# Key and query parts kept once in device memory, repeated by the loads

### What is the reference?

```python
logits = einsum('bhqd,bhkd->bhqk', q_h, k_h) * scale           # text
scores = einsum('bhqd,bhkd->bhqk', q_h, ip_k_h) * scale        # image
text_probs = softmax(einsum('bqc,bkc->bqk', q, k_text) * scale)
sem = einsum('bqc,bnc->bqn', einsum('bqk,bkc->bqc', text_probs, text), ip) * scale
ip_probs = softmax(scores + 0.5 * sem) * spatial_mask
out = (softmax(logits) @ v_text + ip_probs @ v_ip) @ Wout + bout + residual
```

### What was edited?

The two device arrays lose one axis of length 3. Each part is stored once, so a batch has 6 stores of parts in place of 18, and 2 in place of 6 for the queries of layer 1. A load of `ks` repeats the 24 rows of the three parts by a broadcast axis; the load of `qs` becomes three DMAs, one for each query part j, each repeating its 8 rows three times. The counts of the semaphores follow.

```diff
--- before.py
+++ after.py
@@ -79,8 +79,8 @@
 def build(nc, x, xT, ctxT, mask, wk_text, wk_ip, wv_text, wv_ip, wq, wo, bo,
           ident, key_kind, value_ones, first_rows, out):
 
-    k_stack = nc.dram_tensor("k_stack", (LAYERS, B, PARTS, PARTS, D * H, L), BF16, kind="Internal").ap()
-    q_stack = nc.dram_tensor("q_stack", (LAYERS, B, PARTS, PARTS, D * H, S), BF16, kind="Internal").ap()
+    k_stack = nc.dram_tensor("k_stack", (LAYERS, B, PARTS, D * H, L), BF16, kind="Internal").ap()
+    q_stack = nc.dram_tensor("q_stack", (LAYERS, B, PARTS, D * H, S), BF16, kind="Internal").ap()
     sem_q_dram = nc.dram_tensor("sem_q_dram", (B, P, QT, L - T), F32, kind="Internal").ap()
     sem_k_dram = nc.dram_tensor("sem_k_dram", (B, P, 2, L), F32, kind="Internal").ap()
     sem_k32_dram = nc.dram_tensor("sem_k32_dram", (B, P, KC * S), F32, kind="Internal").ap()
@@ -204,13 +204,13 @@
         act_prep = Signal(sem("act_prep"), 18)
         dve_prep = Signal(sem("dve_prep"), 17)
         split_done = Signal(sem("split_done"), len(UNITS))
-        unit_stored = [Signal(sem(f"stored_{u}"), k, 16) for u, k in zip(UNITS, (3, 6, 6, 3))]
+        unit_stored = [Signal(sem(f"stored_{u}"), k, 16) for u, k in zip(UNITS, (1, 2, 2, 1))]
         sem_k_stored = Signal(sem("sem_k_stored"), 1, 16)
         sem_q_stored = Signal(sem("sem_q_stored"), 1, 16)
         sem_k32_stored = Signal(sem("sem_k32_stored"), 1, 16)
         prep_signals = [*ctx_in, *x_in, products, act_prep, dve_prep, split_done, sem_q_stored, sem_k32_stored, sem_k_stored, *unit_stored]
 
-        kq_in = [Signal(sem(f"kq_in{g}"), 2, 16) for g in range(NG)]
+        kq_in = [Signal(sem(f"kq_in{g}"), 1 + PARTS, 16) for g in range(NG)]
         a_ready = Signal(sem("a_ready"), H)
         a_taken = Signal(sem("a_taken"), H)
         m_split = Signal(sem("m_split"), 4 * NG)
@@ -244,7 +244,7 @@
         q1_hi = Signal(sem("q1_hi"), 1)
         q1_rest = Signal(sem("q1_rest"), 1)
         q1_split = Signal(sem("q1_split"), 2)
-        q1_stored = Signal(sem("q1_stored"), 6, 16)
+        q1_stored = Signal(sem("q1_stored"), 2, 16)
         pe_signals = [a_ready, m_turned, s_ready, pv_ready, values_ready, o_turned, y_turned, y_mm, q1_mm, products]
         act_signals = [*([s_copied] if POOLED else []), act_prep, m_row_out, probs_ready, pv_copied, oT_ready, yT_ready, q1_hi]
         dve_signals = [dve_prep, a_taken, s_added, inv_ready, weighed_ready, y_ready, q1_rest]
@@ -340,20 +340,19 @@
                     sp.wait_ge(split_done.sem, split_done.at(b, u + 1))
                     done = unit_stored[u].sem
                     src = parts[u]
-                    for r in range(PARTS):
-                        if name in ("k0", "k1"):
-                            dst = k_stack[int(name[1]), b, r, :, 0:P, :]
-                            sp.dma_start(dst.rearrange("i c k -> c i k"), src).then_inc(done, 16)
-                        elif name == "krem":
-                            for layer in range(LAYERS):
-                                dst = k_stack[layer, b, r, :, P:C, :]
-                                sp.dma_start(dst.rearrange("i c k -> c i k"),
-                                             src[layer * CT:(layer + 1) * CT]).then_inc(done, 16)
-                        else:
-                            dst = q_stack[0, b, :, r, 0:P, :]
-                            sp.dma_start(dst.rearrange("j c k -> c j k"), src[:, :, 0:S]).then_inc(done, 16)
-                            dst = q_stack[0, b, :, r, P:C, :]
-                            sp.dma_start(dst.rearrange("j c k -> c j k"), src[0:CT, :, S:2 * S]).then_inc(done, 16)
+                    if name in ("k0", "k1"):
+                        dst = k_stack[int(name[1]), b, :, 0:P, :]
+                        sp.dma_start(dst.rearrange("i c k -> c i k"), src).then_inc(done, 16)
+                    elif name == "krem":
+                        for layer in range(LAYERS):
+                            dst = k_stack[layer, b, :, P:C, :]
+                            sp.dma_start(dst.rearrange("i c k -> c i k"),
+                                         src[layer * CT:(layer + 1) * CT]).then_inc(done, 16)
+                    else:
+                        dst = q_stack[0, b, :, 0:P, :]
+                        sp.dma_start(dst.rearrange("j c k -> c j k"), src[:, :, 0:S]).then_inc(done, 16)
+                        dst = q_stack[0, b, :, P:C, :]
+                        sp.dma_start(dst.rearrange("j c k -> c j k"), src[0:CT, :, S:2 * S]).then_inc(done, 16)
                 if load_next:
 
                     sp.wait_ge(products.sem, products.at(b, pe_job["k1"]))
@@ -365,10 +364,14 @@
                 sp.dma_start(sem_k32_dram[b], sem_k32_out).then_inc(sem_k32_stored.sem, 16)
 
             def load_kq(layer, b, g):
-                sp.dma_start(ks[0:STACK, g, :, :], k_stack[layer, b].rearrange(
-                    "j i (d h) k -> (j i d) h k", d=D)[:, HG * g:HG * g + HG, :]).then_inc(kq_in[g].sem, 16)
-                sp.dma_start(qs[0:STACK, g, :, :], q_stack[layer, b].rearrange(
-                    "j i (d h) k -> (j i d) h k", d=D)[:, HG * g:HG * g + HG, :]).then_inc(kq_in[g].sem, 16)
+                heads = slice(HG * g, HG * g + HG)
+                sp.dma_start(ks[0:STACK, g, :, :], k_stack[layer, b:b + 1].rearrange(
+                    "a i (d h) k -> a (i d) h k", d=D)[:, :, heads, :].broadcast_to(
+                    (PARTS, PARTS * D, HG, L))).then_inc(kq_in[g].sem, 16)
+                for j in range(PARTS):
+                    sp.dma_start(qs[PARTS * D * j:PARTS * D * (j + 1), g, :, :], q_stack[layer, b, j:j + 1].rearrange(
+                        "a (d h) k -> a d h k", d=D)[:, :, heads, :].broadcast_to(
+                        (PARTS, D, HG, S))).then_inc(kq_in[g].sem, 16)
 
             def load_sem_q(b, slot):
                 sp.dma_start(sem_q[slot], sem_q_dram[b]).then_inc(sem_q_in.sem, 16)
@@ -432,7 +435,7 @@
                         sp.wait_ge(s_ready.sem, s_ready.at(n, HALVES * g))
                         if g == 1 and nxt[0] == 1:
 
-                            sp.wait_ge(q1_stored.sem, q1_stored.at(nxt[1], 6))
+                            sp.wait_ge(q1_stored.sem, q1_stored.at(nxt[1], 2))
                         load_kq(*nxt, g - 1)
                     elif g == 0 and not (edge and n == 0):
                         sp.wait_ge(s_ready.sem, s_ready.at(n, 0))
@@ -453,11 +456,10 @@
                     if g == 4 and q1_here(n, layer):
 
                         sp.wait_ge(q1_split.sem, q1_split.at(n - 1, 2))
-                        for r in range(PARTS):
-                            sp.dma_start(q_stack[1, n - 1, :, r, 0:P, :].rearrange("j c k -> c j k"),
-                                         q_parts[:, :, 0:S]).then_inc(q1_stored.sem, 16)
-                            sp.dma_start(q_stack[1, n - 1, :, r, P:C, :].rearrange("j c k -> c j k"),
-                                         q_parts[0:CT, :, S:2 * S]).then_inc(q1_stored.sem, 16)
+                        sp.dma_start(q_stack[1, n - 1, :, 0:P, :].rearrange("j c k -> c j k"),
+                                     q_parts[:, :, 0:S]).then_inc(q1_stored.sem, 16)
+                        sp.dma_start(q_stack[1, n - 1, :, P:C, :].rearrange("j c k -> c j k"),
+                                     q_parts[0:CT, :, S:2 * S]).then_inc(q1_stored.sem, 16)
 
             def store_y(n, layer):
                 sp.wait_ge(y_ready.sem, y_ready.at(n, 1))
@@ -698,7 +700,7 @@
             def by_query(n, g, i):
 
                 if i == 0:
-                    pe.wait_ge(kq_in[g].sem, kq_in[g].at(n, 2))
+                    pe.wait_ge(kq_in[g].sem, kq_in[g].at(n, 1 + PARTS))
                 j, t = divmod(i, QT)
                 if t == 0:
```

### What does the profiler show before the change?

How to read it: one execution, slowest core, us unless ns; L and a number is a source line. 1 busy time by engine, 2 the same in 40 slices (tenths; PEclk the granted TensorE clock), 3 DMA queues, 4 the chain that set the end, 5 groups by cost and what they waited for, 6 DMA issues and landing times.

```text
span 840.4 us, 18723 instructions
## 1 busy us (share of the span) xinstructions
PE 790.5 (94%) x5952; PEld 432.5 (51%) x5952; DVE 618.9 (74%) x1569; ACT 523.2 (62%) x1099; POOL 311.1 (37%) x789
## 2 busy tenths in 40 slices
PE   5999999779999999999999999999999999999996
PEld 3666766424454555545454545454544545445443
DVE  6444443668888888888888888877778787877871
ACT  2444443336776776777677767676767676776764
POOL 1222222224546454554554464523233232322321
PEclk9999999959999999999999999999999999999998
DMA  8999999943243334243334332323233232332310
GB/s 241 349 309 295 304 313 350 318 167 98 65 134 99 122 88 141 74 123 119 104 101 132 108 99 72 99 66 106 70 90 85 72 87 72 87 87 71 88 29 27
DMA packets 94347, 114.79 MB, mean 137 GB/s; under 512 B 8349, under 2 KB 73885, under 8 KB 94237
## 3 DMA queue, kind: packets, MB, share of 16 engines
q1 hardware_dynamic: 94260, 113.72, 44.9%
HBM read 59.80 MB, written 49.96 MB: 131 GB/s over the span
## 4 chain that ended last, share of the span: by engine, by line
PE 73%; issue 8%; DVE 7%; ACT 4%; SPq 4%; DMA 2%; POOL 0%; ACTq 0%; DVEq 0%; POOLq 0%
PE pv_bank L757 17%; PE by_key L739 16%; PE by_query L706 12%; PE by_query L623 5%; PE by_key L744 5%; ACT probs L943 3%; DVE fused L1083 3%; PE misc L801 2%; PE pv_bank L767 2%; DVE probs L1112 2%; DMA qs<-mrow 2%; PE by_query L634 2%; SPq L350 1%; PE by_query L653 1%; PE by_key L677 1%
## 5 line engine op out<-in xcount | busy, mean ns | idle before, releaser
L943 ACT ACTIVATE probs<-by_key 128x512 f32<-128x512 f32 x440 | 243.5, 590 | 59.0 <-PE by_key L739 54.8
L739 PE MATMUL by_key<-qs,ks 120*128 120x256 bf16 x1280 | 229.4, 276 | 13.8 <-DMA qs<-mrow 5.8
L706 PE MATMUL by_query<-ks,qs 96*128 96x512 bf16 x640 | 212.3, 387 | 7.7 <-DVE mx L1083 6.8
L757 PE MATMUL pv_bank<-probs,vtile 128*32 128x256 f32 x2560 | 179.2, 386 | 6.6 <-issue 5.2
L739 PEld LDWEIGHTS by_key<-qs,ks 120*128 120x128 bf16 x1280 | 98.4, 98 | 160.3 <-issue 69.9
L943 ACT ACTIVATE probs<-probs 128x512 f32<-128x512 f32 x200 | 117.0, 623 | 88.3 <-DVE probs L1112 88.3
L1086 DVE TENSOR_REDUCE mx<-by_query 128x2 f32<-128x870 f32 x160 | 168.9, 1056 | 0.0
L1075 DVE TENSOR_REDUCE mx<-by_query 128x2 f32<-128x154 f32 x320 | 100.8, 315 | 61.2 <-PE by_query L706 57.7
L524 POOL TENSOR_TENSOR weighed<-weighed,mask_sb 128x64 f32<-128x64 f32 x80 | 23.5, 294 | 293.7 <-DVE weighed L1096 293.7
L757 PEld LDWEIGHTS pv_bank<-probs,vtile 128*32 128x32 f32 x2560 | 63.7, 108 | 91.5 <-issue 53.3
L1083 DVE CUSTOM_DVE_ANT_0 fused<-by_query,ctx_sb 128x435 bf16<-128x435 f32 x160 | 92.0, 604 | 0.0
(11 more groups left out here) (120 smaller groups left out, 955.8 us busy)
## 6 DMA issues: line engine op xcount, KB each, us to landing
ks<-k_stack SPq DMA_DIRECT2D x80, 288.0 KB
k_stack<-probs SPq DMA_DIRECT2D x48, 384.0 KB, 4.6
qs<-q_stack SPq DMA_DIRECT2D x80, 144.0 KB
sem_k_dram<-probs SPq DMA_DIRECT2D x16, 512.0 KB, 4.7
sem_k<-sem_k_dram SPq DMA_DIRECT2D x12, 512.0 KB, 5.0
k_stack<-probs SPq DMA_DIRECT2D x48, 96.0 KB, 3.3
q_stack<-probs SPq DMA_DIRECT2D x24, 192.0 KB, 2.3
q_stack<-q_parts SPq DMA_DIRECT2D x24, 192.0 KB, 3.2
```

Source lines behind the costliest of these rows:

```text
L706: mm = pe.matmul(by_query_bank[j % 2][:, t, :], qs[0:MROW, g, j, t * P:(t + 1) * P], ks[0:MROW, g, j, :], start=True, stop=True)
L739: mm = pe.matmul(o[:, c * S:(c + 1) * S], ks[0:KROWS, g, j, k * P:(k + 1) * P], qs[0:KROWS, g, j, :], start=(not here or c == 0), stop=not ...
L757: mm = pe.matmul(pv_bank[VW * j:VW * (j + 1), 0:S], vtile[:, g, c, j, :], probs[:, (HG * g + j) % RING, c * S:(c + 1) * S], start=(c == 0) ...
L943: act.activation(place, src, ACT.Exp, scale=SCALE).then_inc(probs_ready.sem, 1)
```

### What were the times without the change?

| what | before |
| --- | --- |
| median time | 839.74 us |
| profiled execution, its span | 842.15 us, 840.4 us |
| TensorE busy | 790.5 us, 94% of the span |
| VectorE, ScalarE, GpSimd busy | 618.9, 523.2, 311.1 us |
| TensorE in 100 to 120 us (first stage) | busy 20.00 of 20.00 us; DMA share 0.95 |
| TensorE in 160 to 180 us (between the stages) | busy 10.96 of 20.00 us; granted clock 0.65 |
| start of a batch's `by_query` matmul of line 653 | 90.78 us, then 109.38 us: 18.60 us for a batch |
| DMA share in 240 to 500 us and 500 to 840 us | 0.39 and 0.28 |
| DMA issue, `ks<-k_stack` and `qs<-q_stack` | 80 each, 288.0 and 144.0 KB |
| DMA issue, parts stored to `k_stack` | 48 of 384.0 KB and 48 of 96.0 KB |
| DMA issue, parts stored to `q_stack`, first stage | 24 of 192.0 KB and 24 of 48.0 KB |
| DMA issue, parts stored to `q_stack`, second stage | 24 of 192.0 KB and 24 of 48.0 KB |

### Did it help?

The edit cost 0.78% of the run time.

The changed kernel took 848.41 us, the median of 4 runs (846.49 to 849.85), against 840.81 us before: a ratio of 1.0078 (95% interval 1.0061 to 1.0094). It became slower, by 7.6 us. The profiled execution took 846.49 us with a span of 844.7 us; that is the fastest of its four, and the profiled one of before (842.15 us) was among the slower of its kind, so the two traces differ by 4.3 us and it is these 4.3 us that they can explain.

A forecast was written before the change was run, and what follows sets the result against it. TensorE was taken to bound most of the first stage and all behind the handover. Gains of 1.5 + 2.3 + 0.8 = 4.6 us gave a forecast of 835.2 us, range 831.5 to 838.6.

The forecast's parts named there:

- The first stage: Before the handover, TensorE is full at 18.60 us a batch, so 12 fewer stores a batch buy nothing.
- The last batch: End of the first stage: ScalarE's buffer is free in time, so TensorE's products of line 661 come 1.5 us earlier.
- SyncE's backlog of stores: At the handover, twelve issues fewer take SyncE off the path, 2.3 us; the copy into `qs` lands 0.8 us sooner.
- the handover: From first maxima in `mrow`, through their copy into `qs`, to first `by_key`; with the last batch, 4.6 us forecast won.
- The two further issues on SyncE: In each group: about half a microsecond to one, well within SyncE's waits for `mrow` of 5.7 us each.
- The step that failed: Behind the handover: loads are called for two groups ahead of use, so a slower landing should be hidden, costing nothing.
- The term for the time behind the handover: After the first `by_key` TensorE bounds the kernel; further issues and slower loads add nothing to the sum.
- The way to the other side: In 80 groups, issues and repeated rows delay copies 0.12 us: 9.6 us less 4.6, ending 844.7; slower by over 0.3%: 0.07.

### Why was the prediction wrong?

The forecast was 835.2 us, faster by 4.6 us; measured were 848.4 us, slower by 7.6. The main cause is that each new load has an axis of 3 first, so three DMA engines carry all 432 KB of a group in place of 12. The loads of a group then take 8.8 us in layer 1 where they took 4.3, longer than the group itself (an item of five groups took 35.4 us, 7.1 for a group), and the next group's small copy of the maxima, whose work is spread over 12 engines, is held back on a few of them. In layer 1 it lands after 3.00 us on average in place of 2.30, TensorE's matmuls wait 10.1 us for it in place of 0.7 (from 540 us on), and layer 1 becomes 11.1 us longer. With the parts still stored once but the axes ordered so that 8 to 12 engines carry each load, the kernel took 835.42 us; with three copies of the parts and every load left on three engines, layer 1 was again 10.2 us longer. No trace names the engines; that the copies wait behind the loads on the very same three is inferred from these runs and from the copies' completions, of which the ninth came 0.1 us later and the last 0.7.

- The first stage was said to be paced by TensorE, so that fewer stores buy nothing in its steady part. Right: TensorE stays at 20.00 of 20.00 us from 20 to 160 us, while the DMA share from 60 to 80 us falls from 0.92 to 0.49.
- The last batch was to come 1.5 us earlier, as a store no longer holds ScalarE's buffer. Right in its effect: the last batch's products came 18.59 us after those of the batch before, in place of 20.11, and the first maxima are ready at 168.70 in place of 170.72, 2.0 us. The buffer was not free in time, though: ScalarE still waited 2.12 us for it in place of 3.43, short enough to keep TensorE full.
- SyncE's backlog of stores was to leave the path, 2.3 us, and the copy to land 0.8 us sooner. Right, with the second too small, an estimate that no row stood behind: the copy is issued 0.02 us after `mrow`, and takes 2.38 us in place of 3.91, 1.5 us less. Together 5.9 us were won at the handover, against 4.6 forecast. With the loads spread over 8 to 12 engines the first `by_key` still started 5.0 us earlier than before, and that kernel's 835.42 us are where the forecast of 835.2 pointed.
- The two further issues on SyncE in each group were said to fit in its waits of 5.7 us. Right: it still waits 4.1 us for each `mrow`, and the kernel before with its query load cut in three lost 3.5 us at the handover and only 1.0 in layer 1.
- The step that failed: "The loads are called for two groups ahead of their use, so a slower landing should be hidden." The loads' own landing is hidden; no matmul waits for them, since in layer 1 the first one that reads them starts 11.0 us after they are called, in the median. But they were taken for a cost to their own reader alone. They share engines with the small copies, which are needed as soon as they land, and loads on three engines that last for the whole group stand ahead of most copies: 73 of the 80 copies were issued while loads were still landing, none before. The term for the time behind the handover, put at nothing, measured +10.2 us (0.9 won in layer 0, 11.1 lost in layer 1). How a load is spread over the engines was not asked, though the diff put an axis of 3 first in every one.
- The way to the other side was named with the right victim, the copies, held back by 0.12 us in each of 80 groups, but with the wrong causes, further issues and repeated rows. The runs put it on the number of engines. The cost also falls on one layer. In layer 0, where an item takes 45.8 us, 35 of the 40 copies were issued during loads and landed late too, after 2.65 us on average in place of 2.27 (the first one left out), but the matmuls waited for only one of them, 0.9 us, and the layer lost nothing. Layer 1, with 35.4 us an item, lost 0.28 us in each of its 40 groups (11.1 over 40).

The traces explain 4.3 us of the 7.6 between the medians, since the profiled executions happen to lie closer together; where the other 3.3 us arise no trace shows. The run with the load of the residual rows moved ahead, which left the key and query loads on three engines, was profiled at 850.75 us and has 308.84 us from layer 1 on, 1.4 us more than the changed kernel's trace; that hints that a part of the spread comes from there, and does not show it.

### What carries over to other kernels?

When a load is rewritten, look at which axis comes first in it: here an axis of 3, repeated or not, put large transfers on three DMA engines. The reader of such a load may never notice, but small transfers that use the same engines are held back, and if one of those is on the critical path its latency is what is paid. A DMA share that was bursts and has become a low, flat line is the sign to look for. And when waits of weight loads and matmuls are read, only one of the two rows counts.

### What did the runs show of the hardware that was not expected?

- Three engines moved some 75 GB/s together in the flat stretches (74 to 78 in many slices), by estimate about 25 GB/s each; the bursts before reached 292.
- The Trainium skill's page "DMA: Bandwidth & Descriptors", in "Specifications", gives about 27 GiB/s for one engine, which is 29 GB/s; the estimate from the trace lies about a seventh below that.
- The new loads also take longer to issue on SyncE: 0.74 us for the key load in the median where it had been 0.54, and 0.70 for a query load of a third of the size where the whole had taken 0.36. Neither the repeated rows nor the size makes this: with three copies in memory and an axis of 3 kept apart, so that no row is read twice, the issues took 0.74 and 0.71 us, and thirds of the query load without such an axis took 0.37.
- Slow loads seem to harm stores as well: the kernel with three copies and three engines lost 24.5 us up to its first `by_key`, and ScalarE waited up to 10.0 us at once for stores to release its buffers (3.4 before). Its arrays are padded too, and the two were not tested apart; the changed kernel, with the same slow loads and a third of the stores, lost nothing there.
- After the shorter handover TensorE's granted clock was back at 1.00 (its level of 2.4 GHz) from 180 to 200 us, where it had been 0.84 on average. In the 20 us ahead of that it was busy for 14.24 us, against 10.96 before, at a granted clock of 0.66 and 0.65. The first item took 44.7 us in place of 45.8; layer 0 as a whole gained 0.9 us.
